# Tokens dealt anew to the cores, 32 tokens' keys and values beside the loop, and small moves in every engine's order

## The edit

A core now delivers 247 tokens instead of 249 (the first core 319 instead of 305), which leaves history enough to drop tile 0 from layer 1 as well: the list has 19 pairs. Layer 1 still needs the keys and values of the last 32 tokens of tile 0. They are made outside the pairs: four matmuls with the 32 tokens against the raw 32-bit weights, a rotation on VectorE, squares and a copy on ScalarE, additions and norm on GpSimd, four transposes, and two copies into the key tile in place of the carried keys of pair 4; their values go to the scratch in HBM. TensorE's projection 5 goes ahead of the FFN's spread; ScalarE's table load goes ahead of the carry of keys; VectorE's reciprocal of the row sums and one link of the inverse norm are placed earlier; the other moved lines put the turn's boundary elsewhere in the list. From layer 2 on the tables are scaled one tile at a time, for three tiles, instead of two tiles at a time for four.

```diff
-THREE = 4
-OWN = (NT - 1) * P - (THREE - 1) * REACH - W - 1
+THREE = 5
+OWN = (NT - 1) * P - (THREE - 1) * REACH - 1
...
+TABLE_PIECES = [[(0, 2), (2, NT)], [(1, 3), (3, NT)]] + [[(t, t + 1) for t in range(1, NT)] for _ in range(2, LAYERS)]
...
+AFTER = INDEX[(1, 1)]
+LW = 2 * W
...
+        light_tr = sb("light_tr", [P, 2, 512])
+        light_small = sb("light_small", [P, 2, 8])
+        rowsum = light_tr[:, 0, 0:P].rearrange("p (q c) -> p q c", c=4)
+        light_tab = silu_row
+        light_u = qm[0:LW, 0:512]
+        light_v = qm[LW:P, 0:512]
+        light_sq = scl[0:LW, 0:2, :].rearrange("p l c -> p (l c)")
+        light_ss, light_rn = (light_small[0:LW, j, :] for j in range(2))
...
+        def table_count(L, t):
+            return sum(len(p) for p in TABLE_PIECES[:L]) + 1 + sum(t1 <= t for _, t1 in TABLE_PIECES[L])
...
+                if g == AFTER:
+                    sp.wait_ge(l_v_evac, 1)
+                    for a in range(2):
+                        sp.dma_start(v_scr[P:P + W, a * HP * DH:(a + 1) * HP * DH], qm[LW + W * a:LW + W * a + W, 0:512]).then_inc(l_v_stored, 16)
+                    sp.wait_ge(l_v_stored, 32)
...
-                after(pool, rotated, 4 * (LAST_TILE[L - 2] + 1) if L > 1 else 0)
-                r = slice(2 * h, 2 * h + 2)
-                pool.tensor_tensor(tabl[L % 2][:, r, :], tab[:, r, :], scl[:, L:L + 1, :].broadcast_to([P, 2, 4 * DH]), ALU.mult).then_inc(tabs_ready, 1)
+                t0, t1 = TABLE_PIECES[L][h]
+                after(pool, rotated, 4 * (INDEX[(L - 2, t1 - 1)] + 1) if L > 1 else 0)
+                pool.tensor_tensor(tabl[L % 2][:, t0:t1, :], tab[:, t0:t1, :], scl[:, L:L + 1, :].broadcast_to([P, t1 - t0, 4 * DH]), ALU.mult).then_inc(tabs_ready, 1)
...
+            def light_add():
+                pool.wait_ge(l_rotated, 1)
+                lu, lt = light_u.rearrange("p (h d) -> p h d", d=DH), light_tr[0:LW, :, :].rearrange("p s (h d) -> p s h d", d=DH)
+                for x in range(2):
+                    lo, hi = slice(32 * x, 32 * x + 32), slice(32 - 32 * x, 64 - 32 * x)
+                    pool.tensor_tensor(lu[:, :, lo], lt[:, 0, :, lo], lt[:, 1, :, hi], ALU.add).then_inc(l_added, 1)
+            def light_unit():
+                pool.wait_ge(l_summed, 1)
+                pool.tensor_scalar(light_ss, light_ss, NORM_GUARD, None, ALU.max).then_inc(l_guarded, 1)
+                pool.wait_ge(l_guarded, 1)
+                pool.tensor_tensor(light_rn, light_ss, exponent[0:LW, :].broadcast_to([LW, 8]), ALU.pow).then_inc(l_inv, 1)
+                pool.wait_ge(l_inv, 1)
+                pool.wait_ge(l_added, 2)
+                lu = light_u.rearrange("p (h d) -> p h d", d=DH)
+                pool.tensor_tensor(lu, lu, light_rn.unsqueeze(2).broadcast_to([LW, 8, DH]), ALU.mult).then_inc(l_normed, 1)
...
+            pool.tensor_tensor(light_tab[0:LW, :], light_tab[0:LW, :], scl[0:LW, 1, 2 * DH:4 * DH], ALU.mult).then_inc(l_tab_ready, 1)
...
-            for g in range(-4, G + 1):
+            for g in range(-4, G + 2):
+                if live(g - 2):
+                    ffn_diagonal(g - 2)
+                if live(g):
+                    fold_squares(g)
+                    add_halves(g, 1, 0)
+                    add_halves(g, 1, 1)
+                    unit(g, 0)
+                    unit(g, 1)
+                if live(g + 3):
+                    weights(g + 3)
+                if live(g + 1):
+                    add_halves(g + 1, 0, 0)
                 if live(g + 4):
                     table_half(g + 4)
                 if live(g + 1):
                     add_halves(g + 1, 0, 1)
                 if live(g - 1):
                     ffn_inv_deviation(g - 1)
-                    ffn_diagonal(g - 1)
-                if live(g + 1):
-                    fold_squares(g + 1)
-                    add_halves(g + 1, 1, 0)
-                    add_halves(g + 1, 1, 1)
-                    unit(g + 1, 0)
-                    unit(g + 1, 1)
-                if live(g + 4):
-                    weights(g + 4)
-                if live(g + 2):
-                    add_halves(g + 2, 0, 0)
...
+            def light_out():
+                act.wait_ge(l_projected, 1)
+                act.activation(light_v, ps[LW:P, O_BANK[0], :], ACT.Copy).then_inc(l_v_evac, 1)
+                act.wait_ge(tabs_ready, 4)
+                act.wait_ge(l_rotated, 1)
+                act.activation(light_sq, ps[0:LW, O_BANK[0], :], ACT.Square).then_inc(l_squared, 1)
+            def light_keys():
+                act.wait_ge(l_trans, 1)
+                act.wait_ge(scored, 2 * AFTER)
+                for a in range(2):
+                    r = slice(DH * a, DH * a + DH)
+                    act.activation(kT[r, a, :, 0:W].rearrange("p (c j) n -> p c j n", c=2), ps[r, A_BANK, 0:4 * LW].rearrange("p (j c n) -> p c j n", c=2, n=W), ACT.Copy,
+                                   scale=cst[r, C_KS:C_KS + 1]).then_inc(l_k_evac, 1)
...
+                if g == AFTER - 3 and function == ACT.Gelu:
+                    light_out()
...
                     evac_o(g + 1, 0)
+                if live(g):
+                    load_table(ACT.Exp, g)
                 if live(g + 2):
                     carry_k(g + 2)
-                if live(g):
-                    load_table(ACT.Exp, g)
                 if live(g + 3):
                     square(g + 3, 0)
...
+            def light_project():
+                pe.wait_ge(f_x, 2)
+                for j in range(1, PARTS):
+                    pe.wait_ge(in_wqkv[j], 32)
+                pe.wait_ge(rotated, 4 * AFTER - 1)
+                for c in range(4):
+                    mm = pe.matmul(ps[W * c:W * c + W, O_BANK[0], :], xT[:, 1 + P - W:1 + P], wraw[:, INNER + 512 * c:INNER + 512 * c + 512], start=True, stop=True)
+                mm.then_inc(l_projected, 1)
+            def light_transposes():
+                pe.wait_ge(l_normed, 1)
+                pe.wait_ge(f_x, 2 * AFTER - 2)
+                for j in range(4):
+                    mm = pe.transpose(ps[:, A_BANK, LW * j:LW * j + LW], light_u[:, P * j:P * j + P], ident[0:LW, 0:LW])
+                mm.then_inc(l_trans, 1)
...
+                if g == AFTER - 1 and c == 3:
+                    light_project()
...
+                if g == AFTER and b == 1:
+                    light_transposes()
...
+                if g == AFTER:
+                    pe.wait_ge(l_k_evac, 2)
...
+                if g == AFTER - 2 and b == 0:
+                    pe.wait_ge(l_squared, 1)
+                    pe.wait_ge(l_v_evac, 1)
...
+                if live(g):
+                    transpose_o(g, 1)
...
                     project(g + 2, 3)
                     project(g + 2, 4)
+                    project(g + 2, 5)
                 if live(g):
                     ffn_spread(g)
-                if live(g + 2):
-                    project(g + 2, 5)
                 if live(g + 1):
...
-                if live(g + 1):
-                    transpose_o(g + 1, 1)
...
+            def light_rotate():
+                v.wait_ge(l_projected, 1)
+                v.wait_ge(l_tab_ready, 1)
+                k = ps[0:LW, O_BANK[0], :].rearrange("p (h d) -> p h d", d=DH).unsqueeze(1).broadcast_to([LW, 2, 8, DH])
+                cs = light_tab[0:LW, :].unsqueeze(1).rearrange("p a (s d) -> p s a d", d=DH).broadcast_to([LW, 2, 8, DH])
+                v.tensor_tensor(light_tr[0:LW, :, :].rearrange("p s (h d) -> p s h d", d=DH), k, cs, ALU.mult).then_inc(l_rotated, 1)
+            def light_sums():
+                v.wait_ge(l_squared, 1)
+                v.tensor_reduce(light_ss, light_sq.rearrange("p (h d) -> p h d", d=DH), AX, ALU.add).then_inc(l_summed, 1)
...
-                v.wait_ge(tabs_ready, 2 * L + 1 + t // 2)
+                v.wait_ge(tabs_ready, table_count(L, t))
...
-                    row_sums(g)
+                    inv_sums(g)
                 if live(g + 1):
                     square_sums(g + 1)
                 if live(g - 1):
                     ffn_gated(g - 1, 0)
                 if live(g + 1):
                     guard_sums(g + 1)
...
-                if live(g):
-                    inv_sums(g)
...
+                    inv_norms(g + 1, 4)
                 if live(g - 1):
                     ffn_add_x(g - 1)
                 if live(g + 1):
-                    inv_norms(g + 1, 4)
                     inv_norms(g + 1, 5)
...
+                if live(g + 1):
+                    row_sums(g + 1)
```

More of the change, by code:

```diff
@@ L178, in program @@
         pick4 = sb("pick4", [P, 4])
-        rowsum = sb("rowsum", [P, 32, 4])
+        light_tr = sb("light_tr", [P, 2, 512])
[6 more added lines that the diff above has]
+        light_ss, light_rn = (light_small[0:LW, j, :] for j in range(2))
         sign, size = (prod[:, 2 * D:4 * D], fg[:, 0:2, :].rearrange("p k n -> p (k n)"))
@@ L219, in program @@
             sem(n) for n in ("f_bsum", "f_bias", "f_gate", "f_a", "f_gelu", "f_ag", "f_y", "f_x"))
```

(38 more changed lines are left out.)

## The computation

```python
def local_layer(x):                      # six times, with weights of its own
    q, k, v = split(shift_tokens(x) @ Wqkv)      # 16 heads x 64
    q, k = l2norm(q) * q_scale, l2norm(k) * k_scale
    q, k = rotary(q) * scale, rotary(k) / scale
    # windows of 32 tokens: a query sees its own window and the one before,
    # at most 32 tokens back
    x = softmax(8 * q @ k.T + mask) @ v @ Wo + x
    h = layernorm(shift_tokens(x)) * g + b
    a, gate = split(h @ W1 + b1)                 # 2 x 341
    return a * gelu(gate) @ W2 + b2 + x
# shift_tokens: the upper 64 channels of a token come from the token before
```

## Where the time went without the edit

| | before |
|---|---|
| measured time, median of 3 | 480.18 us (478.65 to 481.09) |
| time of the profiled execution | 481.02 us |
| its span, slowest core (core 1) | 479.4 us |
| spans of the cores | 474.8 to 479.4 us |
| TensorE matmul busy | 422.2 us (88%) |
| VectorE busy | 360.9 us (75%) |
| ScalarE busy | 332.7 us (69%) |
| GpSimd busy | 332.8 us (69%) |
| chain that ended last | TensorE 53%, GpSimd 19%, issue 12%, VectorE 8%, ScalarE 5%, DMA 2% |

### One profiled run, no edit

One profiled execution on the slowest core, in us unless ns is written; L12 is line 12 of the kernel. 1 busy time (PEld: TensorE's weight loads), 2 busy tenths in 40 slices (PEclk: granted clock), 3 DMA queues, 4 the chain that ended last, 5 costly groups with the idle time before them and its releaser, 6 DMA issues.

```text
span 479.4 us, 12101 instructions; the slowest of 8 cores (474.8 to 479.4 us)
## 1 busy us (share of the span) xinstructions
PE 422.2 (88%) x4599; PEld 336.6 (70%) x4599; DVE 360.9 (75%) x799; ACT 332.7 (69%) x598; POOL 332.8 (69%) x254
## 2 busy tenths in 40 slices
PE   2877779799999998998799989999899999999684
PEld 2644567578778786786687867778677777787663
DVE  4796893878878868888667887887978878878332
ACT  2670134579778778887688977878778778777542
POOL 7599176596696786967959678696696786756200
PEclk9957576999999999999989999999999999999887
DMA  6863531145364461562617625266154443241300
GB/s 168 226 222 115 163 97 37 45 89 125 98 133 99 117 185 60 119 138 85 133 45 223 146 78 133 76 192 175 47 133 116 152 90 93 42 133 57 77 1 16
DMA packets 24775, 53.66 MB, mean 112 GB/s; under 512 B 2800, under 2 KB 7024, under 8 KB 24720
## 3 DMA queue, kind: packets, MB, share of 16 engines
q1 hardware_dynamic: 24720, 52.91, 42.0%
HBM read 42.08 MB, written 10.81 MB: 110 GB/s over the span
## 4 chain that ended last, share of the span: by engine, by line
PE 53%; POOL 19%; issue 12%; DVE 8%; ACT 5%; DMA 2%; SPq 1%; POOLq 0%; DVEq 0%
PE ps L837 11%; PE ps L850 11%; POOL u L378 7%; PE ps L899 6%; PE ps L961 6%; PE ps L941 6%; POOL u L393 5%; PE ps L1000 4%; PE ps L1009 2%; POOL sq L386 2%; ACT pr L599 2%; DMA tr<-in_x 2%; POOL tabl L367 2%; POOL frs L398 1%; POOL fdiag L403 1%
## 5 line engine op out<-in xcount | busy, mean ns | idle before, releaser
L1310 DVE TENSOR_TENSOR tr<-ps,tabl 128x1024 f32<-128x1024 f32 x80 | 96.2, 1222 | 42.2 <-ACT sq L567 42.1
L393 POOL TENSOR_TENSOR u<-u,rn 128x1024 f32<-128x1024 f32 x40 | 75.3, 1904 | 73.7 <-DVE rn L1090 73.7
L378 POOL TENSOR_TENSOR u<-tr 128x512 f32<-128x512 f32 x80 | 100.8, 1276 | 12.8 <-DVE tr L1310 12.8
L567 ACT ACTIVATE sq<-ps 128x512 f32<-128x512 f32 x80 | 47.8, 599 | 50.5 <-PE ps L837 48.4
L837 PE MATMUL ps<-whi,xs 128*128 128x512 f32 x240 | 78.1, 408 | 0.0
L837 PE MATMUL ps<-wlo,xs 128*128 128x512 f32 x120 | 57.7, 481 | 4.5 <-issue 2.9
L837 PEld LDWEIGHTS ps<-whi,xs 128*128 128x128 f32 x240 | 47.5, 198 | 9.6 <-issue 2.9
L595 ACT ACT_TABLE_LOAD x40 | 51.3, 1283 | 0.7
L386 POOL TENSOR_TENSOR sq<-sq 128x1024 f32<-128x1024 f32 x20 | 47.5, 2373 | 5.0 <-ACT sq L567 5.0
L591 ACT ACTIVATE kT<-ps 64x512 f32<-64x512 f32 x80 | 47.2, 589 | 2.2 <-PE ps L850 0.8
L961 PE MATMUL ps<-od,wo 128*128 128x128 f32 x320 | 44.4, 282 | 0.7 <-ACT od L609 0.7
(11 more groups left out here) (188 smaller groups left out, 846.0 us busy)
## 6 DMA issues: line engine op xcount, KB each, us to landing
vf<-v_scratch SPq DMA_DIRECT2D x80, 256.0 KB, 5.1
v_scratch<-vs SPq DMA_DIRECT2D x20, 512.0 KB, 2.6
wraw<-in_wqkv SPq DMA_DIRECT2D x18, 512.0 KB, 8.0
wo<-in_wo SPq DMA_DIRECT2D x6, 512.0 KB, 7.2
w<-in_w SPq DMA_DIRECT2D x6, 341.0 KB, 7.6
w<-in_w SPq DMA_DIRECT2D x6, 192.0 KB, 8.6
od<-in_w SPq DMA_DIRECT2D x3, 341.0 KB, 4.0
tr<-in_x SPq DMA_DIRECT2D x3, 256.0 KB, 8.0
```

Of the source, the lines that this page charges most:

```text
L378: pool.tensor_tensor(uh[:, j, :, :, lo], th[:, j, :, 0, :, lo], th[:, j, :, 1, :, hi], ALU.add).then_inc(added, 1)
L393: pool.tensor_tensor(x, x, rn[:, g % 2, j * H:(j + 1) * H].unsqueeze(2).broadcast_to([P, H, DH]), ALU.mult).then_inc((q_normed, k_normed)[ ...
L567: act.activation(sq[:, c * 512:c * 512 + 512], ps[:, QK_BANK[c], :], ACT.Square).then_inc(squared, 1)
L1310: v.tensor_tensor(tr[:, c, :, :].rearrange("p s (h d) -> p s h d", d=DH), q, cs, ALU.mult).then_inc(rotated, 1)
```

## On the chip

Change in run time: -4.2%.

The changed kernel takes 460.28 us (median of 4 runs, 459.94 to 461.19) against 480.63 us before, measured beside it: a ratio of 0.958 with a 95% interval of 0.9538 to 0.9622.

What follows compares the result with a forecast made beforehand. The prediction took TensorE to bound the turn, with the softmax chain close behind. Dropped turn, 32 tokens' work, and moves with tables summed as 480.2 - 19.2 + 4.5 - 1 = 464.5 us, range 459.5 to 470.

Steps and rivals of the forecast that it cites:

- a dropped turn: Loop: taking out one whole turn gives 19.2 us, the mean of 365.4/19, since the removed tile has the same work.
- The 32 tokens: Work added on the path for the 32 tokens: put at 4.5 us as a whole.
- four matmuls: TensorE, 32 tokens' work: four of 512 columns cost at most 2.1 us, less if the column groups overlap.
- a wait of ScalarE for VectorE's rotation: 32 tokens' work: ScalarE waits for the rotation before it squares, up to 1.2 us.
- transposes and copies ahead of the scores: Two turns later: four transposes and two copies stand ahead of the scores, about 2 us.
- the additions: GpSimd, 32 tokens' work: additions, 1.28 us for a full one, fall into its idle time.
- the smaller tables: GpSimd's table scaling: counted as nothing, since GpSimd has slack.
- the moves: Moves of order in the loop: they give little, at most 0.1 us a turn.
- TensorE waits for the exponential all the same: Projection 5 ahead of the spread fills TensorE's 0.54 us diagonal wait, but 0.84 us for the exponential remains.
- TensorE bounds the turn: Loop: TensorE is busy 18.45 of 19.0 us, with the chain through the softmax close behind.
- The strongest way to the other side: FFN work behind the third value projection lengthens every turn by over 0.8 us; kernel ends at 481 us; slower: 0.02.
- a term of -1 us: Moves of order and smaller tables in the loop: together a gain of about 1 us.

## Review

### Why the range held and where the sum was wrong

**The main cause: one turn less.** The kernel went from 480.6 to 460.3 us mainly because its loop has one turn less, which gave 19.2 us. The loop is the distance from the first exponential to the last, here always on core 5, whose clock did not fall. It was forecast that a dropped turn is worth a mean turn of before, 19.2 us. In size that held. With the old order and old tables put back, so that only the dropped turn and the work for the 32 tokens remain, the kernel took 465.5 us against 479.9 us, and the loop was 13.5 us shorter. In that kernel the three turns with the 32 tokens' work were 19.96, 19.95 and 22.34 us instead of 18.85 us, 5.7 us more (in the changed kernel it is 4.7 us, as the third of them gains 1.0 us from the tables and the order too), so the turn itself gave 13.5 + 5.7 = 19.2 us. That it met the mean is partly luck. The mean was taken on the slowest core, where one turn of 22.96 us with a lowered clock is in it (on core 5 it is 362.7/19 = 19.1 us), and the turn that is gone took 18.86 us; the other 0.3 us came from other turns, of which one became 0.7 us shorter and one 0.3 us longer.

**The 32 tokens: near the forecast in size, with one cause wrong.** The forecast was 4.5 us, from four matmuls (at most 2.1 us), a wait of ScalarE for VectorE's rotation (up to 1.2 us), and transposes and copies ahead of the scores (about 2 us). The three turns lost 4.7 us on an undisturbed core: 1.15, 1.16 and 2.4 us. The matmuls took 1.06 us, half of their bound. ScalarE did not wait for the rotation at all. The timelines of core 5 in the second of these turns show it (start us, us, engine, line, operation; idle before):

```profile
123.22 1.21 DVE L1411 TENSOR_TENSOR light_tr<-ps,silu_row 64x1024 f32<-64x1024 f32 x1
...
125.92 0.59 ACT L636 ACTIVATE qm<-ps 64x512 f32<-64x512 f32 x1
126.53 0.59 ACT L639 ACTIVATE scl<-ps 64x512 f32<-64x512 f32 x1
127.03 0.58 ACT L687 ACTIVATE pT<-ps 128x512 f32<-128x512 f32 x1
...
127.66 1.08 PE L1050 MATMUL ps<-vf,pT 128*32 128x128 f32 x32 [1.23 <-ACT pT L687]
```

The rotation ended at 124.43 us, before ScalarE came to the 32 tokens. What cost time is that ScalarE's copy and squares, 0.59 us each, stand ahead of its copy of the transposed probabilities pT, for which TensorE then waited 1.23 us; without the 32 tokens' work it does not wait there. That this is also about 1.2 us is luck. The third turn's 2.4 us are mostly a wait of TensorE, 1.70 us, for the two key copies of ScalarE. The additions and the norm on GpSimd fell into its wait for the inverse norm, as forecast for the additions: in the third turn that wait was 0.75 instead of 3.46 us. On some cores the granted clock fell after TensorE's wait of 1.70 us and the turn was 1.6 us longer (22.99 instead of 21.36 us). Taken out altogether, the work gave 6.4 us, 453.9 instead of 460.3 us: the 4.7 us and that fall on the slowest core.

**The step that failed: tables and order are worth 5.2 us, not 1.** The forecast counted the smaller tables as nothing, "since GpSimd has slack", and the moves as 0.1 us a turn at most, through TensorE's wait for the FFN's diagonal. With both put back the kernel took 465.5 us and its loop was 6.5 us longer; with the tables alone put back it took 463.1 us, with a loop 4.0 us longer. GpSimd's mean load hid that in a turn with a table scaling GpSimd's own ring sets the length. The timeline of GpSimd on core 5 of the kernel before, one such turn (start us, us, line, operation; idle before):

```profile
221.78 2.52 POOL L378 TENSOR_TENSOR u<-tr 128x512 f32<-128x512 f32 x2
227.96 3.76 POOL L393 TENSOR_TENSOR u<-u,rn 128x1024 f32<-128x1024 f32 x2 [3.65 <-DVE rn L1090]
231.69 2.36 POOL L361 TENSOR_TENSOR wlo<-wraw,whi 128x1024 fp32r<-128x1024 f32 x1
234.01 1.28 POOL L378 TENSOR_TENSOR u<-tr 128x512 f32<-128x512 f32 x1
235.25 1.27 POOL L367 TENSOR_TENSOR tabl<-tab,scl 128x512 f32<-128x512 f32 x1
236.48 1.28 POOL L378 TENSOR_TENSOR u<-tr 128x512 f32<-128x512 f32 x1
237.72 0.57 POOL L398 TENSOR_TENSOR frs<-fvar,exponent 128x1 f32<-128x1 f32 x1
238.38 0.61 POOL L403 TENSOR_SCALAR fdiag<-cst,frs 128x128 f32<-128x128 f32 x1
238.96 2.37 POOL L386 TENSOR_TENSOR sq<-sq 128x1024 f32<-128x1024 f32 x1
...
241.29 2.51 POOL L378 TENSOR_TENSOR u<-tr 128x512 f32<-128x512 f32 x2
```

From additions to additions it is 241.29 - 221.78 = 19.51 us, and GpSimd works in all of it but for 3.65 us, in which it waits for the inverse norm rn. That is no slack: VectorE makes rn from the squares that GpSimd folded just before (sq), so the wait belongs to the same ring. "Ring" means here the chain of work from one operation of GpSimd to the same operation a turn later. The same timeline after the change:

```profile
204.16 2.52 POOL L409 TENSOR_TENSOR u<-tr 128x512 f32<-128x512 f32 x2
210.13 3.77 POOL L428 TENSOR_TENSOR u<-u,rn 128x1024 f32<-128x1024 f32 x2 [3.46 <-DVE rn L1198]
213.86 2.39 POOL L392 TENSOR_TENSOR wlo<-wraw,whi 128x1024 fp32r<-128x1024 f32 x1
216.20 1.28 POOL L409 TENSOR_TENSOR u<-tr 128x512 f32<-128x512 f32 x1
217.43 0.73 POOL L398 TENSOR_TENSOR tabl<-tab,scl 128x256 f32<-128x256 f32 x1
218.12 1.28 POOL L409 TENSOR_TENSOR u<-tr 128x512 f32<-128x512 f32 x1
...
222.93 2.51 POOL L409 TENSOR_TENSOR u<-tr 128x512 f32<-128x512 f32 x2
```

18.77 us from additions to additions. The scaling fell from 1.27 to 0.73 us, 0.54 us, and the wait for rn from 3.65 to 3.46 us, 0.19 us: together 0.73 of the 0.74 us. In the three turns of 19.0 to 19.1 us that wait was 3.7 to 3.8 us. With the old tables alone put back such turns took 19.3 to 19.6 us; with VectorE's two moves alone put back they took 18.9 to 19.4 us.

**Why VectorE's two moves shorten the wait.** Its guard of the square sums is a 128x32 operation that took 0.23 us at its shortest, and 1.09 us in the turn of before shown above: it started at 223.26 and ended at 224.35 us, and GpSimd's additions ended at 221.78 + 2.52 = 224.30 us. In the timeline of VectorE before it is this line:

```profile
223.26 1.09 DVE L1323 TENSOR_SCALAR ss<-ss,guard 128x32 f32<-128x32 f32 x1
```

The timeline of VectorE after the change shows it in the turn above:

```profile
204.61 0.25 DVE L1475 RECIPROCAL ri<-rs 128x16 f32<-128x16 f32 x1
204.78 1.16 DVE L1440 TENSOR_REDUCE ss<-sq 128x32 f32<-128x1024 f32 x1
205.86 0.33 DVE L1532 SCALAR_TENSOR_TENSOR fg<-ps,b,fg 128x128 f32<-128x128 f32 x1
206.11 0.60 DVE L1446 TENSOR_SCALAR ss<-ss,guard 128x32 f32<-128x32 f32 x1
...
209.24 0.19 DVE L1196 SCALAR_TENSOR_TENSOR ra<-rn 128x32 f32<-128x32 f32 x1
...
209.87 0.18 DVE L1198 SCALAR_TENSOR_TENSOR rn<-ra,rn 128x32 f32<-128x32 f32 x1
```

It ends at 206.71 us, and GpSimd's additions at 204.16 + 2.52 = 206.68 us. The reciprocal now runs before it, in time that is lost anyway; with the moves undone it runs behind it, ahead of the norm (the guard, the reciprocal, the link behind the moved one and the last link in that kernel, on VectorE of core 5):

```profile
208.34 0.92 DVE L1446 TENSOR_SCALAR ss<-ss,guard 128x32 f32<-128x32 f32 x1
209.18 0.24 DVE L1475 RECIPROCAL ri<-rs 128x16 f32<-128x16 f32 x1
...
211.97 0.19 DVE L1196 SCALAR_TENSOR_TENSOR ra<-rn 128x32 f32<-128x32 f32 x1
...
212.61 0.18 DVE L1198 SCALAR_TENSOR_TENSOR rn<-ra,rn 128x32 f32<-128x32 f32 x1
```

From the guard's end to the end of rn it is 212.79 - 209.26 = 3.53 us there and 210.05 - 206.71 = 3.34 us after the change. With the two moves undone most turns were 0.1 to 0.2 us longer, two of them 0.4 and 0.6 us, together 3.0 us from the first exponential to the last, and the kernel took 463.2 us. Neither move was tried alone. In these two turns the norm's first link starts 0.25 us behind the guard's end with the moves undone and 0.19 us after the change, and the link behind the moved one (L1196) 2.71 and 2.53 us. So of 0.18 us, 0.06 us is lost at the first link, where the reciprocal stands ahead, and the larger part only later, up to the moved link.

The Trainium skill, "SBUF — State Buffer", section "Who interferes with whom", says that VectorE in a two-port mode, which a tensor_scalar can enter, and GpSimd exclude each other, and that the later one "fully blocks". This case's trace agrees: the guard ended 0.02 to 0.05 us behind GpSimd's additions in the turns read.

**TensorE's move was rated rightly, its bound was not.** The forecast said that TensorE waits for the exponential all the same. With that move alone undone the weight loads' wait for the diagonal rose from 3.6 to 13.1 us in total and the kernel took 460.5 us, no change. But "TensorE bounds the turn" failed for the turns fed by a scaling, where GpSimd waited for nothing but rn; the sum of mean busy times could not show it.

**The strongest way to the other side** was turns longer by over 0.8 us through the new order. It did not happen: on core 5 no turn outside the three with the 32 tokens' work became longer than its counterpart of before.

The range, 459.5 to 470 us, held 460.3 us near its lower end: 4.2 us below the forecast of 464.5 us, mainly because a term of -1 us measured -5.2 us.

### What to carry to other kernels

List the distance from turn to turn before costing a small move. Where turns differ in length, the longer ones have a bound of their own, and an engine that is busy for only 69% of the kernel, as GpSimd was here, can set it if its wait is answered by work that depends on itself. In such a ring every tenth of a microsecond counts once per turn. Work that the ring does not need is best placed where the ring waits anyway, as the reciprocal is here ahead of the guard, and not between two links of the chain that ends the wait.

### What the runs showed of the hardware

- A 128x32 tensor_scalar on VectorE was drawn out to as much as 1.09 us, each time until 0.02 to 0.05 us after GpSimd's running 128x512 addition ended; where none was running it took 0.23 us. The profile counts this as VectorE's busy time, so the waits show nothing of it; only the comparison of its end with the other engine's timeline does.
- After one and the same wait of TensorE, 1.70 us, the granted clock fell on cores 2 and 7 (0.93 on average over the 25 us from 143 us on) and stayed at 1.00 on the other six. One such fall cost 1.6 us, and with eight cores the slowest one sets the time.
- GpSimd's scaling took 1.27 us for 512 elements a partition and 0.73 us for 256: halving the size saved 0.54 us, 43%.
